# Two graph layers on one core: PSUM operands in both edge loops, evenly spread comparisons with one-byte keys in the sorting pass, and row copies moved inside the first loop

**Trace summary.** How to read it: one execution, slowest core, us unless ns; L and a number is a source line. 1 busy time by engine, 2 the same in 40 slices (tenths; PEclk the granted TensorE clock), 3 DMA queues, 4 the chain that set the end, 5 groups by cost and what they waited for, 6 DMA issues and landing times. The chain is left out here.

```text
span 3098.7 us, 62924 instructions
## 1 busy us (share of the span) xinstructions
PE 2613.8 (84%) x11284; PEld 1569.2 (51%) x11284; DVE 2594.6 (84%) x6057; ACT 1715.2 (55%) x5224; POOL 1725.4 (56%) x1675
## 2 busy tenths in 40 slices
PE   3468888899889988897667776999999999999986
PEld 1234444455444444475666663444444444444446
DVE  6079999899999999646867746999999999999975
ACT  3423333333333333222343436888888888888854
POOL 0067777777777777401000007777777777777730
PEclk9999999999999999856899988999999999999995
DMA  9956666666665555601898983333333333333340
GB/s 245 318 97 98 101 99 98 97 97 98 97 97 99 98 99 96 58 0 49 222 241 226 246 240 90 88 88 88 88 88 88 88 88 88 88 88 88 86 38 26
DMA packets 628723, 349.73 MB, mean 113 GB/s; under 512 B 437795, under 2 KB 567490, under 8 KB 628281
## 3 DMA queue, kind: packets, MB, share of 16 engines
q0 software_dynamic: 85808, 191.51, 28.6%
q1 hardware_dynamic: 320800, 74.69, 14.0%
q10 hardware_dynamic: 222048, 82.76, 10.7%
HBM read 269.80 MB, written 138.18 MB: 132 GB/s over the span
## 5 line engine op out<-in xcount | busy, mean ns | idle before, releaser
L618 PE MATMUL pa<-msg,hot 128*125 128x449 f32 (+1 forms) x3328 | 1429.4, 573 | 173.0 <-DVE msg L1269 115.5
L575 POOL DMA_INDIRECT ring<-table,ring x832 | 855.0, 1028 | 385.8 <-issue 221.3
L618 PEld LDWEIGHTS pa<-msg,hot 128*125 128x125 f32 x3328 | 600.2, 190 | 821.1 <-issue 678.2
L903 ACT ACTIVATE gsh<-ring 128x160 f32<-128x160 f32 x832 | 287.7, 416 | 523.2 <-DMA ring<-table,ring 422.5
L605 POOL DMA_INDIRECT ring<-rows,idx x416 | 427.3, 1027 | 187.4 <-issue 187.4
L1199 DVE TENSOR_TENSOR acc<-acc,pa 125x449 f32 (+1 forms) x832 | 520.3, 625 | 8.3 <-PE pa L618 7.8
L605 POOL DMA_INDIRECT x_all<-rows,idx x416 | 427.9, 1029 | 126.8 <-issue 126.2
L618 PE MATMUL pw<-fc,hT 64*128 64x192 f32 (+1 forms) x3328 | 430.4, 357 | 0.0
L913 ACT ACTIVATE gsh<-x_all 128x160 f32<-128x160 f32 x1248 | 408.4, 420 | 0.1
L913 ACT ACTIVATE gsh<-ring 128x160 f32<-128x160 f32 x1248 | 408.3, 420 | 0.0
L618 PE MATMUL pw<-x_all,hot 125*128 x1664 | 285.0, 327 | 111.2 <-issue 49.4
(11 more groups left out here) (234 smaller groups left out, 3234.5 us busy)
## 6 DMA issues: line engine op xcount, KB each, us to landing
rows<-msg ACTq DMA_DIRECT2D x208, 320.0 KB, 5.3
keyb<-keyD SPq DMA_DIRECT2D x104, 256.0 KB, 4.6
ordE<-in_edge_attr POOLq DMA_DIRECT2D x1, 19880.0 KB, 120.7
rows<-ordE SPq DMA_DIRECT2D x208, 64.0 KB
rows<-ordE ACTq DMA_DIRECT2D x208, 64.0 KB
ring<-table,ring POOLq DMA_INDIRECT x832
ring<-ord SPq DMA_DIRECT2D x416, 16.0 KB
ring<-ordM SPq DMA_DIRECT2D x416, 10.0 KB
```

Source lines behind the costliest of these rows:

```text
L575: pool.indirect_dma_start(gath[:, u % SL, t * F:(t + 1) * F], None, table, bass.IndirectOffsetOnAxis(ap=src_t, axis=0)).then_inc(gathered[ ...
L618: return nc.tensor.matmul(o, l, r, start=start, stop=stop)
L903: last = nc.scalar.activation(x_sh0[:, b2, t, :], gath[:, u2 % SL, t * F:(t + 1) * F], ACT.Copy, scale=rowsM[:, u2, t * META:t * META + 1])
```

**Starting point.**

| what | value |
|---|---|
| time before, median of 3 runs | 3085.99 us (3084.46 to 3093.52) |
| profiled execution, its own time | 3100.35 us |
| its span | 3098.7 us |

**Reference program.**

```python
# layer 0: edges read x[src] and are averaged by dst
w   = silu(edge_attr_16 @ Wfc1) @ Wfc2                    # 192 per edge
e0, e1 = f0[src], f1[src]                                 # gathered node rows
mid = [w0*e0*sh0, w3*(e1 . sh1), w1*e0 (x) sh1, w2*e1*sh0]
n   = segment_sum(mid, dst) / count(dst)
x   = layernorm(x + sc + (n_s @ Wa) * conv(n))
# layer 1: edges read x[dst] and are summed by src
w   = relu(edge_attr_64 @ W_fc1) @ W_fc2                  # 224 per edge
tp  = [w0*xs, w3*(xv . sh), w1*xs (x) sh, w2*xv, w4*cross(xv, sh)]
agg = segment_sum(tp, src) / 32
x   = layernorm(x + gate(agg @ W_out + skip))
```

**Patch.** It has four parts. (1) In both loops the row of node numbers that the one-hot is compared with lies in PSUM, in the unused columns of the weight banks, and so do loop 0's three direction values `sh`, which ScalarE copies there in each step; the two subtractions that make the local keys become one. (2) The placements of the pass are spread over its stages by a fixed rate, so that the number left after the last stage falls from 27 to 8. (3) Their keys are bytes, not bfloat16, and VectorE, not ScalarE, makes them. (4) The prologue copies only the first 5792 rows of the two edge feature arrays; the other 23 x 4096 rows are copied by SyncE's queue, one part at the start of each of loop 0's first 23 turns of 8 steps. SyncE reads 16 row positions at once per turn.

```diff
-FIRST = 5
+COPIED = 23
+FIRST = E - COPIED * 4096
...
-        keyD = nc.dram_tensor("keyD", (7 * TILE, TILE), BF16).ap()
+        keyD = nc.dram_tensor("keyD", (7 * TILE, TILE), U8).ap()
...
-        hot = hot_all[:, :, 0:T * BN].rearrange("p b (t n) -> p b t n", t=T)
+        hot = hot_all[:, :, :].rearrange("p b (t n) -> p b t n", t=T)
...
+        def iota_ps(k, b):
+            n = fc2[k].shape[1]
+            return pw[:, b, 0:TILE // (PW - n), n:PW]
+
+        def sh_ps(b):
+            return pw[:, b, 2, 192:192 + T * 3].rearrange("p (t m) -> p t m", m=3)
...
-        def turns(eng, k, body, after, midway=None):
+        def turns(eng, k, body, after, copy=None):
+            if copy:
+                copy(0)
             for u in range(UN):
                 body(u, u, 0)
-            if midway:
-                with eng.Fori(1, FIRST) as i:
+            if copy:
+                with eng.Fori(1, COPIED) as i:
+                    copy(i)
                     for u in range(UN):
                         body(i * UN + u, u, i)
-                midway()
-            with eng.Fori(FIRST if midway else 1, WHOLE[k]) as i:
+                eng.wait_ge(s_more, 16 * 2 * COPIED)
+            with eng.Fori(COPIED if copy else 1, WHOLE[k]) as i:
                 for u in range(UN):
         def sort_schedule(stage, turn, place):
-            n, s = 0, 0
+            n, s, turns_ = 0, 0, 0
             for level in range(1, 18):
                 for j in range(level - 1, -1, -1):
                     if level > 10 and j in (level - 1, 9):
                         turn(level, j == 9, n)
                         place(s)
                         place(s + 1)
-                        s += 2
+                        s, turns_ = s + 2, turns_ + 1
                     stage(level, j, n)
                     n += 1
-                    place(s)
-                    s += 1
+                    while s < 2 * turns_ + n * (NSTEP[0] - 36) // 153:
+                        place(s)
+                        s += 1
             for s in range(s, NSTEP[0]):
                 place(s)
...
-            sp.dma_start(same(ord16[0:E, :], 1250), same(edge_attr_16, 1250)).then_inc(s_ident, 16)
+            sp.dma_start(same(ord16[0:FIRST, :], 1448), same(edge_attr_16[0:FIRST, :], 1448)).then_inc(s_ident, 16)
...
+            starts = [sp.alloc_register(f"start{n}") for n in range(16)]
+
             def load_rows(s, u, turn):
+                if u == 0:
+                    sp.load(starts, start_i[0][0:1, bass.ds(s * 2, 16)])
-                    at_ = bass.ds(piece(sp, 0, s, h), PIECE[0])
+                    at_ = bass.ds(sp.snap(starts[u * 2 + h], min_val=0, max_val=E), PIECE[0])
...
-            turns(sp, 0, load_rows, 0, lambda: sp.wait_ge(s_ident64[1], 16))
+            aside = sp.value_load(flag_i[0:1, 1:2], min_val=0, max_val=E + STEP)
+
+            def copy(i):
+                if not isinstance(i, int):
+                    sp.wait_ge(s_more, i * (16 * 2))
+                    sp.sem_inc(passed[0], 1)
+                r = i * 4096 + FIRST
+                for to, frm, n in ((ordE, edge_attr_64, 64), (ord16, edge_attr_16, 64)):
+                    sp.dma_start(to[bass.ds(r + aside, 4096), :].rearrange("(a r) w -> a (r w)", r=n),
+                                 frm[bass.ds(r, 4096), :].rearrange("(a r) w -> a (r w)", r=n)).then_inc(s_more, 16)
+            turns(sp, 0, load_rows, 0, copy)
             sp.wait_ge(rows_in[0][UN - 2], WHOLE[0] * 64)
...
-            pool.dma_start(same(ordE[0:first, :], 16, 1024), same(edge_attr_64[0:first, :], 16, 1024)).then_inc(s_ident64[0], 16)
-            pool.dma_start(same(ordE[first:E, :], 70, 1136), same(edge_attr_64[first:E, :], 70, 1136)).then_inc(s_ident64[1], 16)
+            pool.dma_start(same(ordE[0:FIRST, :], 16, 1448), same(edge_attr_64[0:FIRST, :], 16, 1448)).then_inc(s_ident64, 16)
 
             pool.wait_ge(s_flag, 1)
...
                 def body(s, u, turn):
+                    s3 = s - 3
+                    if k == 0 and is_step(s3):
+                        act.wait_ge(weighted[0], s3 + 1)
+                        nc.scalar.copy(sh_ps((u + 1) % 2), rowsM[:, (u - 3) % UN, :].rearrange("p (t w) -> p t w", t=T)[:, :, 1:4]).then_inc(sh_in, 1)
                     if is_step(s):
...
-                turns(act, k, body, 2)
+                turns(act, k, body, 3 if k == 0 else 2)
...
-            act.wait_ge(s_keyt, 1)
-            for c in range(2):
-                w = min(4 * TILE, 7 * TILE - c * 4 * TILE)
-                last = nc.scalar.copy(keyrow[:, c * 4 * TILE:c * 4 * TILE + w], banks[:, c, 0, 0:w])
-            last.then_inc(s_keyrow, 1)
...
+            def lay_iota(k):
+                for b in range(2):
+                    to = iota_ps(k, b)
+                    last = cp(to, iota[:, 0:TILE].rearrange("p (a c) -> p a c", c=to.shape[2]))
+                last.then_inc(s_lay, 1)
...
-                            sh = R[:, :, 1:4].unsqueeze(3)
+                            sh = sh_ps(b).unsqueeze(3)
...
-                        n = T // PARTS[k]
-                        for h in range(PARTS[k]):
-                            klh = kl_bulk[:, bass.ds(s * T + h * n, n)] if k == 0 else kl[:, h * n:h * n + n]
-                            last = ts(klh, key[:, h * n:h * n + n],
-                                      blk125[k][:, bass.ds(s * PARTS[k] + h, 1)], None, ALU.subtract)
-                        last.then_inc(P, 1)
+                        kls = kl_bulk[:, bass.ds(s * T, T)] if k == 0 else kl[:, :]
+                        of = blk125[k][:, bass.ds(s * PARTS[k], PARTS[k])].unsqueeze(2).to_broadcast([128, PARTS[k], T // PARTS[k]])
+                        tt(kls.rearrange("p (h n) -> p h n", h=PARTS[k]), key.rearrange("p (h n) -> p h n", h=PARTS[k]), of, ALU.subtract).then_inc(P, 1)
+
+                        def one_hot():
+                            i_ps = iota_ps(k, b)
+                            a, c = i_ps.shape[1:]
+                            tt(hot[:, b, :, :].rearrange("p t (a c) -> p t a c", c=c), i_ps.unsqueeze(1).to_broadcast([128, T, a, c]),
+                               kls.unsqueeze(2).unsqueeze(3).to_broadcast([128, T, a, c]), ALU.is_equal).then_inc(P, 1)
                         if not before(s, 2):
                             dve.wait_ge(scattered[k], s * PARTS[k] - PARTS[k])
                         dve.wait_ge(weighted[k], s + 1)
                         if k == 0:
                             dve.wait_ge(scaled[0], s + 1)
+                            dve.wait_ge(sh_in, s + 1)
                             X0 = x_sh0[:, b, :, :]
                             tt(tq[:, :, :], Wt[:, :, 96:160], Gs, ALU.mult).then_inc(P, 1)
                             tt(A4, Gv, shv, ALU.mult).then_inc(P, 1)
                             tt(M[:, :, 0:S], Wt[:, :, 0:S], X0[:, :, 0:S], ALU.mult).then_inc(P, 1)
                             after(1)
-                            tt(hot[:, b, :, :], iota[:, 0:BN].unsqueeze(1).to_broadcast([128, T, BN]),
-                               kl_bulk[:, bass.ds(s * T, T)].unsqueeze(2).to_broadcast([128, T, BN]), ALU.is_equal).then_inc(P, 1)
+                            one_hot()
                             tt(Mv[:, :, :, S:96], X0[:, :, S:F].rearrange("p t (m v) -> p t m v", m=3), wv(64), ALU.mult).then_inc(P, 1)
                             after(2)
                             tt(Mv[:, :, :, 0:S], tqb, shs, ALU.mult).then_inc(P, 1)
...
-                            tt(hot[:, b, :, :], iota[:, 0:BN].unsqueeze(1).to_broadcast([128, T, BN]),
-                               kl[:, :].unsqueeze(2).to_broadcast([128, T, BN]), ALU.is_equal).then_inc(P, 1)
+                            one_hot()
...
+            def narrow_keys():
+
+                dve.wait_ge(s_keyt, 1)
+                wide_ = hot_all[:, :, :].rearrange("p b w -> p (b w)")
+                ts(part1[:, :], part[:, :], 1.0, None, ALU.add)
+                for c in range(2):
+                    w = min(4 * TILE, 7 * TILE - c * 4 * TILE)
+                    last = ts(wide_[:, c * 4 * TILE:c * 4 * TILE + w], banks[:, c, 0, 0:w], -1.0, 1.0, ALU.max, ALU.add)
+                last.then_inc(s_keyt, 1)
+                dve.wait_ge(s_keyt, 2)
+                ts(keyrow, wide_[:, 0:7 * TILE], 255.0, None, ALU.min).then_inc(s_keyrow, 1)
+
             def stage_sums(g):
 
+                if isinstance(g, int) and g == 1:
+                    narrow_keys()
...
+            dve.wait_ge(s_kron, 1)
+            lay_iota(0)
             edge_loop(0)
...
-                ts(hot_all[:, b, :], keys_s, part[:, 0:1], None, ALU.is_equal).then_inc(hot_made, 1)
+                ts(hot_all[:, b, :], keys_s, part1[:, 0:1], None, ALU.is_equal).then_inc(hot_made, 1)
...
+            dve.wait_ge(x_out, NSTEP[0])
+            lay_iota(1)
             edge_loop(1)
```

More of the change, by code:

```diff
@@ L7 @@
 I32 = mybir.dt.int32
-BF16 = mybir.dt.bfloat16
+U8 = mybir.dt.uint8
 ALU = mybir.AluOpType
@@ L82, in gnn_kernel @@
```

(33 more changed lines are left out.)

**After the run.** The edit saved 4.8% of the run time.

The kernel takes 2939.13 us (2936.93 to 2941.39, 4 runs) against 3085.94 us for the kernel before, measured beside it: a ratio of 0.952, 95% interval 0.9503 to 0.9537. The profiled execution's span went from 3098.7 to 2939.7 us, 159.0 us less. That is 12 us more than the 146.8 us between the medians, because the profiled execution of the kernel before took 3100.35 us, 14 us above its median, and that of the kernel after 2941.39 us, 2 us above.

The account below looks back on a forecast made before the run. The prediction took a different bound in each stretch: bulk copies in the prologue, GpSimd's gathers in loop 0, VectorE in loop 1. Its terms, 45 + 50 + 30 + 27 = 152 us, gave 2934 us, range 2865 to 3000.

Parts of the forecast that it names:

- Prologue: Before loop 0: moving 30 MB of bulk copies out removes ScalarE's wait for its first rows; 45 us gained, not 85.
- Loop 0: In loop 0: PSUM operands free gathers held by VectorE's two-SBUF-operand products; step from about 5.4 to 5.15 us, 50 us gained.
- The fear: In loop 0: about 30 MB of copies through shared DMA engines and ScalarE's added small copy may eat part of 50 us.
- Loop 1: In loop 1, where VectorE is busy 957 of 960 us: one key operation instead of two saves 0.13 us a step, 27 us.
- Pass: Between the loops: key loads halve and 19 of 27 placements left after the sort move between its stages; 30 us gained.
- The strongest way to the other side: In loop 0: copies sharing SyncE's queue delay rows and gathers, 0.9 us a step, 187 us; about 3120 us; slower 0.03.

**Why the prediction was right.**

The kernel went from 3085.94 to 2939.13 us, 4.8% less. The main cause is loop 0, 62.8 of the 159.0 us that the profiled span lost: its pace is set by GpSimd's indirect gathers, and in the kernel before a gather was held when it started while VectorE was working on two SBUF operands. Of the loop's 832 gathers 221 were held, for 66.1 us in all; with one operand of each pair in PSUM 2 were, for 0.1 us. The mean gather fell from 1.028 to 0.946 us, and 832 x 0.082 = 68 us is the size of the loop's gain. With the operands of both loops put back into SBUF, and ScalarE's copy of the direction values gone with them, the kernel took 3018.84 us, a ratio to the kernel before of 0.9744 instead of 0.952, and loop 0 was back at 1114.2 us against 1117.5 before and 1054.7 after. The other gains are the prologue (44.3 us), loop 1 (36.5 us) and the pass between the loops that sorts the edges and places their rows (16.9 us).

The forecast was 2934 us, 5 us from the measured time, as a sum of four gains. Taken one by one:

- **Prologue, 45 us forecast, 44.3 us measured: right, and for the reason given.** The forecast was that the bulk copies hold back the `ordM` stores and the first rows, and that only ScalarE's 45.0 us of waiting for those rows can be gained, since its own preparation comes before. That wait went to 2.5 us. VectorE's wait ahead of clearing `acc` fell from 85.7 to 38.8 us; in the program it is for the `ordM` stores, which SyncE's queue issued from 88.1 to 136.0 us before and from 81.4 to 101.8 us after. It did not fall to nothing, because these stores stand in that queue behind two stores of prepared nodes. With all rows copied ahead of the loop again, loop 0 started at 186.2 us instead of 141.8 and the kernel took 2993.74 us, a ratio of 0.965.
- **Loop 0, 50 us forecast, 62.8 us measured: the mechanism was right, the size too small.** The step that was mis-sized is the new step time: 5.15 us was assumed because TensorE and VectorE were busy 4.8 to 4.9 us a step, while 1054.7 / 208 is 5.07 us. Four free gathers and their gaps, 4 x (0.946 + 0.30) = 4.98 us, are nearly the whole step, and away from the first and last 100 us of the loop GpSimd never pauses longer than 0.32 us between gathers. TensorE and VectorE fit beneath them. The fear that the copies or ScalarE's added small copy would eat part of it did not come true for the copies: with all of them ahead of the loop again, loop 0 took 1059.6 us. VectorE does wait 72.1 us of the loop for ScalarE's copy, but that lies beneath GpSimd's pace too.
- **Loop 1, 27 us forecast, 36.5 us measured: right in kind, mis-sized.** The saving was taken as 0.13 us a step; the key operations went from 0.35 us for two to 0.15 us for one, and 208 x 0.20 less the slightly longer one-hot (about 676 ns for 512 elements, after 657 ns for 500) is 37.6 us. With two key subtractions again, loop 1 took 1122.4 us against 1123.2 before, with the PSUM operand still there. With the operands back in SBUF it took 1095.4 us, so the single operation made about three quarters of the gain or more.
- **Pass, 30 us forecast, 16.9 us measured: the term that failed.** The step said that the placements left after the sort move in between stages where engines idle. They do move: the time after the sort fell from 84.4 to 46.7 us. But they are not free there: the part up to the end of the sort grew from 364.6 to 385.4 us, so 37.7 us gained gave 20.8 us back. TensorE's busy time in that part grew from 266.5 to 290.5 us and VectorE's from 277.5 to 286.8 us; that these shared engines, and not the stores, set the price is not shown. The halved key loads brought little: with the old spread and one-byte keys the pass took 444.8 us against 449.0.
- **The strongest way to the other side, that the copies in SyncE's queue delay rows and gathers by 0.9 us a step, did not happen.** The DMA engines' busy share in loop 0 rose from 0.63 to 0.73, and the mean gather was 946 ns with the copies in the loop and 948 ns without.

The errors of size in the loops (13 and 10 us too little) and the one in the pass (13 us too much) cancelled in part: the four terms make 152 us as forecast and 160.5 us as measured in the profiles. The medians differ by only 146.8 us, because the profiled execution of the kernel before was 14 us above its median. That the sum came within 5 us is therefore partly luck. It is not luck that each sign was right and that loop 0 and the prologue were the two largest gains. The order of the other two was wrong: the pass was put above loop 1 and came out below it.

What stays open: the 8.7 us of loop 1 that came back with the operands in SBUF; how loop 0's gain divides between the one-hot's row and the direction values, which were undone together (from 400 to 1200 us of the kernel before the one-hot accounts for 10.0 of 49.3 us of excess); what SyncE's reading of 16 positions at once is worth, which no run undid; and how the pass's small gain divides between spread and bytes beyond the 6 to 13 us of the spread.

The Trainium skill, page "SBUF — State Buffer", section "Who interferes with whom", says that a VectorE instruction with two SBUF inputs contends with a GpSimd instruction that reads SBUF, and that the later one blocks fully until the first is done. This case's trace agrees where VectorE is first: of 600 gathers of loop 0 before, the 168 long ones all met such an operation, and their excess ended with it. It does not show the other way round: 131 of VectorE's products on two SBUF operands began while a gather was running, more than 0.12 us after its start, and took 943 to 952 ns, no longer than the rest.

**What to carry to other kernels.**

When GpSimd issues indirect gathers without pause, look for its long ones and at what VectorE is doing when they start; if it is an operation on two SBUF operands, put one of the two into unused PSUM, even though VectorE's own time for it stays the same. A gather that is long in every step can also be a follower that keeps step with a full VectorE, so undo the two suspects one at a time before naming the cause. Bulk copies that a loop needs only piece by piece can move from a prologue into it, as long as the loop isn't bound by DMA; and work moved from a tail into the gaps of a shared phase can cost part of its gain there, here 20.8 of 37.7 us.

**What the runs showed of the hardware that was not expected.**

- In loop 0 the hold is all or nothing and sharp: a gather is free or it waits out the operation that it met (to 0.02 us in all 168 cases), up to 0.84 us late on a product of 0.95 us. Only the gather's start counts; an operation that begins later in its 0.95 us costs it nothing (of 334 gathers that met only such a one, none was long). In loop 1 of the kernel before, the hold ran on through a second such operation, which had begun before the first ended.
- A PSUM operand made VectorE itself no faster: the product of 768 elements a partition took 949 ns from SBUF and 944 ns with one operand in PSUM. Loop 0's gain is GpSimd's alone.
- In loop 1 four free gathers and their gaps would take 5.0 us a step, and VectorE's step is longer. Just one gather of each step meets the operations on two SBUF operands, and its hold makes up the difference: 0.33 us at 5.34 us a step, 0.16 us at 5.16 us, and 0.33 us again at 5.35 us with two key subtractions put back. It looks like a cost and is a wait.
- A comparison of 512 keys took 481 ns with bfloat16 and 482 ns with one-byte keys; only the load got smaller.
